# The older batch's softmax output, split in two around the last half's score transpose

## The chip, the cores and the metric

The kernel runs on one core of a Trainium2 chip. The metric is the device time of one execution in microseconds (us). Engines are named as in the profile: PE is TensorE's matmul, PEld its weight load, DVE is VectorE, ACT is ScalarE, POOL is GpSimd, SP is SyncE.

## What is computed

Two cross-attention layers, one after the other, on 16 batches of 512 tokens of width 256, with a context of 64 rows for each batch. The first layer looks at three context rows around an index for each token, with 16 heads. The second layer is the one whose end the change touches:

```python
q = gelu(x @ Wq + bq)            # x: [16, 512, 256], output of the first layer
k = gelu(ctx @ Wk + bk)          # [16, 64, 256]
v = gelu(ctx @ Wv + bv)
w = softmax(einsum('bqp,bnp->bqn', q, k), axis=-1)
out = einsum('bqn,bnp->bqp', w, v) @ Wf + bf
x = out + x                      # residual
y = (x - mean(x)) * rsqrt(var(x) + 1e-5) * ln_gamma + ln_beta
```

The kernel folds Wf and bf into the values ahead of time (tile vfd), so that for each batch the output is softmax weights times vfd, added to x, then a layer norm over the 256 columns.

## The kernel before

Each engine has its own program, written out by hand, and semaphores order them. A loop of 17 steps runs the batches as a pipeline: in each step different batches are at different stages. When the loop is over, a hand-written tail finishes the last two batches: OLD (number 14) and LAST (number 15). LAST goes through the tail in two halves of 256 tokens (h = 0 and 1), so that its two halves can follow each other through the engines.

The tail's last part, after the matmuls of LAST's queries, does this for LAST's half h: scores of 64 keys against 256 tokens (half_score, L910); a copy of them to SBUF on DVE (half_scores_move, L1518); a transpose to token rows on PE (half_score_rows, L924); the row maxima on DVE (half_maxima, L1522); two exponentials with row sums on ACT (half_exp, L1202); their scaling on DVE (half_exp_weights, L1527 and L1529); a transpose back on PE (half_exps_transposed, L928); a copy to SBUF on ACT (half_copy_exps, L1207); and the output matmuls (half_output, L934), which add to x' in PSUM. x' gets there by four transposes (half_back, L919). Two batch-norm-statistics instructions on DVE (final_stats, L1538) read each result.

OLD's softmax is one stage ahead: its scaled exponentials are transposed (exps_transposed, L818), copied to eT by DVE (copy_exps, L1514), and its output (function output, L826) is four matmuls that add to OLD's x' in PSUM banks 6 and 7. Its x' was put there earlier.

These four matmuls contract over 64 keys. The keys of eT stand in two halves of the partitions: tokens of row tiles 0 and 1 have theirs on partitions 0 to 63 and their result in bank 6, those of row tiles 2 and 3 on partitions 64 to 127 and bank 7. The order of the four in output alternates between the halves:

```python
for u in range(2):
    for h in range(2):
        half = slice(h * K, (h + 1) * K)
        i = mm(rows_out(2 * h + u), eT[half, u, :], vfd[half, n, :], ...)
i.then_inc(z_mm, 1)
```

Each fp32 matmul call is two MATMUL instructions in the trace: output has 4 calls and 8 instructions.

DVE's program at this place is: copy_exps(OLD), half_scores_move(1), half_maxima(1), half_exp_weights(0), final_stats(0, 0), half_exp_weights(1), final_stats(0, 1), final_parts(0, 0), final_stats(1, 0), final_stats(1, 1), final_parts(1, 1), and then the normalisation. The first argument of final_stats is the batch (0 for OLD, 1 for LAST), the second the half. An engine goes through its program in order. ACT's program here is: half_gelu(1), the load of the Exp table (L1139), half_exp(0), half_exp(1), half_copy_exps(0), half_copy_exps(1), final_normalise.

Of the kernel before, what the change touches and what calls it, by code (L numbers as in the profile page):

```python
# [5 lines left out]
B, T, D, K, H = 16, 512, 256, 64, 16  # L6
# [18 lines left out]
def xattn_pair(nc: bass.Bass, xT, x, ctx, ctxT, idx, vectors, wq0T, wk0T, wv0T, wo0T,  # L25
# [9 lines left out]
    with es:  # L35
        def sb(name, shape, dt=f32):
            return es.enter_context(nc.sbuf_tensor(name, shape, dt))

        def sem(name):
            return es.enter_context(nc.semaphore(name))  # L40
# [16 lines left out]
        vfd = sb("vfd", [P, B, D])  # L57
# [35 lines left out]
        eT = sb("eT", [P, 2, P])  # L93
# [14 lines left out]
        def rows(t):  # L108
# [48 lines left out]
        eT_mm, eT_ready, z_mm = map(sem, ("eT_mm", "eT_ready", "z_mm"))  # L157
        stats_ready, parts_ready, gap_ready, mean_ready, var_ready, rstd_ready, nbias_ready = map(sem, (
            "stats_ready", "parts_ready", "gap_ready", "mean_ready", "var_ready", "rstd_ready", "nbias_ready"))
        twice_ready = sem("twice_ready")  # L160
        pair_ready, last_pair = sem("pair_ready"), sem("last_pair")
        kvs_zero = [sem(f"kvs_zero_{r}") for r in range(2)]
        kvs_in = [sem(f"kvs_in_{r}") for r in range(2)]
# [10 lines left out]
        def out_rows(j, at=0, cols=D):  # L174

            at += (j % 2) * D
            return ps[:, 6 + j // 2, at:at + cols]
# [20 lines left out]
        OLD = B - 2  # L198
# [11 lines left out]
        def half_out(h, i, at=0, cols=D):  # L210
            return ps[:, HALF_OUT[h][i], at:at + cols]
# [297 lines left out]
        def _(pe):  # L509
            mm = nc.tensor.matmul  # L510
# [19 lines left out]
            def product(o, hi, lo, m_hi, m_lo, start, stop, done=None):  # L530

                mm(o, hi, m_hi, start=start, stop=False)  # L532
                mm(o, lo, m_hi, start=False, stop=False)  # L533
                last = mm(o, hi, m_lo, start=False, stop=stop)  # L534
                if stop and done is not None:
                    last.then_inc(done, 1)
                return last
# [30 lines left out]
            def weight(name, c, e):  # L568
                return (t[name][:, c, e * P:(e + 1) * P] for t in (w_hi, w_lo))
# [245 lines left out]
            def exps_transposed(n, bank):  # L815
                pe.wait_ge(enf_ready, n + 1)
                for pair in range(2):
                    i = nc.tensor.transpose(ps[:, bank, (2 + pair) * P:(3 + pair) * P], tile_pair(enf, pair), ident)  # L818
                i.then_inc(eT_mm, 1)

            def output(n, rows_out):
                pe.wait_ge(eT_ready, n + 1)
# [3 lines that stand above are left out]
                        i = mm(rows_out(2 * h + u), eT[half, u, :], vfd[half, n, :], start=False, stop=True, skip_group_check=True)  # L826
                i.then_inc(z_mm, 1)

            def old_project():
                pe.wait_ge(oh_ready, 2 * OLD + 2)  # L830
                pe.wait_ge(ol_ready, 2 * OLD + 2)
                for i in (1, 0):
                    for c in range(DC):
                        product(ps[:, O0_BANKS[i], :], *weight("o0", c, i), o_hi[:, c, :], o_lo[:, c, :], c == 0, c == DC - 1, xp_mm)
# [71 lines left out]
            def half_score(h):  # L906
                pe.wait_ge(half_q1, 2 * h + 2)
                for c in range(DC):
                    for i in range(2):
                        t = mm(ps[i * K:(i + 1) * K, HALF_SC[h], 0:P], k1T[:, c, LAST * K:(LAST + 1) * K],  # L910
                               q1T_last[:, c, (2 * h + i) * P:(2 * h + i + 1) * P], start=(c == 0), stop=(c == DC - 1))
                t.then_inc(half_scT, 1)

            def half_back(h):
                if h == 0:
                    pe.wait_ge(zn_ready, 2 * (OLD - 1) + 2)
                for i in range(2):
                    for c in range(DC):
                        mm(half_out(h, i, c * P, P), xpT_last[:, c, (2 * h + i) * P:(2 * h + i + 1) * P], ident,  # L919
                           is_transpose=True, start=(c == 0), stop=False, skip_group_check=True)  # L920

            def half_score_rows(h):
                pe.wait_ge(half_scT_cp, h + 1)
                nc.tensor.transpose(ps[:, HALF_SC[h], P:2 * P], scT_last[:, h, :], ident).then_inc(half_sc, 1)  # L924

            def half_exps_transposed(h):
                pe.wait_ge(half_enf, h + 1)
                nc.tensor.transpose(ps[:, HALF_SC[h], 2 * P:3 * P], tile_pair(enf_last, h), ident).then_inc(half_eT_mm, 1)  # L928
# [11 lines left out]
            output(OLD - 1, out_rows)  # L940
            picked_values(LAST, UP, 4)
            old_project()
            pe.wait_ge(wn_ready, LAST + 1)
            picked_values(LAST, DOWN, 0)
# [20 lines left out]
            half_score_rows(0)  # L965
            exps_transposed(OLD, OLD_SC)
            half_score(1)
            half_back(0)
            half_score_rows(1)
            output(OLD, out_rows)  # L970
            half_exps_transposed(0)
            half_back(1)
            half_output(0)
# [272 lines left out]
        def _(dve):  # L1246
# [284 lines left out]

            def final_stats(m, h):
                if m == 0:
                    dve.wait_ge(z_mm, OLD + 1)
                else:
                    dve.wait_ge(half_z, h + 1)
                for i in range(2):
                    last = V.bn_stats(fin_stats_t[:, m, 2 * h + i, :], out_rows(2 * h + i) if m == 0 else half_out(h, i))  # L1538
                last.then_inc(fin_stats, 1)
# [60 lines left out]
            half_maxima(1)  # L1600
            half_exp_weights(0)
            final_stats(0, 0)
            half_exp_weights(1)
            final_stats(0, 1)
            final_parts(0, 0)
            final_stats(1, 0)
            final_stats(1, 1)
            final_parts(1, 1)
# [45 lines left out]
```

## Time and profile before

| what | us |
|---|---|
| median of 3 runs (lowest, highest) | 340.69 (340.58, 340.76) |
| the profiled execution | 340.69 |
| its span, first to last instruction | 338.9 |
| PE busy in the span | 324.2 (96%) |
| DVE busy in the span | 287.2 (85%) |
| ACT busy in the span | 250.3 (74%) |

The table shows averages over the whole span; the stage of the change is its last 14 us, and has to be read by itself. Times in the rows below are counted from the span's start. The end of a PE instruction is modelled: a 256-column fp32 pass that shows as 0.38 us frees the array for the next one after 0.21 to 0.22 us.

### The profile page before, as it was taken

Reading aid. Unit: us, or ns where it says so; the run is one execution under the profiler, and the core shown is the slowest. Engines: PE = TensorE matmul, PEld = TensorE weight load, DVE = VectorE, ACT = ScalarE, POOL = GpSimd, SP = SyncE. Lnnn points to the kernel's source line nnn. Section 1 sums busy time; section 2 is a strip of 40 time slices with the busy share of each in tenths; the row PEclk is TensorE's granted clock in tenths of the full one; section 3 lists DMA queues with packets and bytes.
Section 4 is the critical chain, followed back from the end, with each engine's and each line's share of the span. In section 5 each row is a group of like instructions: output and inputs, shape, how many; then the busy total and the mean of one; then the engine's idle time right before and its main releaser. Section 6 shows DMA issues by size and latency. Waiting matters only on the chain.

```text
span 338.9 us, 5711 instructions
## 1 busy us (share of the span) xinstructions
PE 324.2 (96%) x1914; PEld 238.9 (70%) x1914; DVE 287.2 (85%) x456; ACT 250.3 (74%) x598; POOL 231.9 (68%) x233
## 2 busy tenths in 40 slices
PE   8999999999999999999999999999999999999980
PEld 3675778868686878676768687777778686867750
DVE  2789598888888888898989989898888888889766
ACT  4798523587878796969696969697888878785752
POOL 4416170246979696979888797979797979765414
PEclk9999999999999999999999999999999999999996
DMA  7986735934343433426161717162525343110103
GB/s 233 390 263 192 199 113 125 253 90 132 86 181 98 162 118 132 148 95 185 65 215 62 218 62 214 67 202 78 190 88 166 100 147 100 50 62 0 64 0 124
DMA packets 30268, 46.34 MB, mean 137 GB/s; under 512 B 2400, under 2 KB 16736, under 8 KB 30240
## 3 DMA queue, kind: packets, MB, share of 16 engines
q1 hardware_dynamic: 27264, 37.86, 36.9%
q0 software_dynamic: 2016, 7.34, 5.3%
q10 hardware_dynamic: 960, 0.79, 0.7%
q8 instruction: 15, 0.25, 0.3%
q14 instruction: 13, 0.11, 0.1%
HBM read 25.14 MB, written 8.39 MB: 99 GB/s over the span
## 4 chain that ended last, share of the span: by engine, by line
PE 79%; DVE 11%; ACT 5%; DMA 2%; issue 2%; ACTq 0%; DVEq 0%
PE ps L532 12%; PE ps L533 12%; PE ps L534 12%; PE ps L583 7%; PE ps L610 6%; PE ps L577 6%; PE ps L782 4%; PE ps L668 4%; PE ps L703 4%; PE ps L749 4%; DMA vfd<-wv0T 2%; PE ps L564 2%; PE ps L673 1%; PE ps L792 1%; DVE kv L1261 1%
## 5 line engine op out<-in xcount | busy, mean ns | idle before, releaser
L1297 DVE TENSOR_TENSOR qkp<-ps,bufs 128x1024 f32<-128x1024 f32 x48 | 56.0, 1218 | 9.5 <-ACT bufs L1039 8.1
L443 POOL TENSOR_TENSOR bufs<-bufs,lng_twice 128x1024 f32<-128x1024 f32 x14 | 33.7, 2409 | 26.7 <-ACT bufs L1078 24.6
L432 POOL TENSOR_TENSOR qkp<-qkp 128x1024 f32<-128x1024 f32 x15 | 36.0, 2398 | 21.6 <-DVE qkp L1308 21.6
L389 POOL TENSOR_TENSOR x_lo<-x_ring,x_hi 128x1024 fp32r<-128x1024 f32 x16 | 38.2, 2388 | 8.1 <-ACT x_hi L1035 8.1
L1116 ACT ACTIVATE xp_hi<-bufs 128x512 fp32r<-128x512 f32 x28 | 17.7, 632 | 31.9 <-DVE bufs L1385 31.9
L1308 DVE TENSOR_TENSOR qkp<-ps,wn 128x1024 f32<-128x1024 f32 x31 | 37.6, 1214 | 3.8 <-PE ps L583 3.8
L448 POOL TENSOR_TENSOR bufs<-bufs,lnb_row 128x1024 f32<-128x1024 f32 x14 | 33.5, 2396 | 0.1
L1039 ACT ACTIVATE bufs<-ps 128x512 f32<-128x512 f32 x32 | 19.2, 602 | 14.3 <-PE ps L534 14.3
L532 PE MATMUL ps<-x_hi,wh_q 128*128 128x512 f32 x64 | 26.6, 416 | 0.1
L1046 ACT ACTIVATE bufs<-bufs 128x256 f32<-128x256 f32 x64 | 25.6, 407 | 0.0
L1078 ACT ACTIVATE bufs<-ps,nbias,half_rstd 128x256 f32<-128x256 f32 x52 | 25.2, 566 | 0.4
L533 PE MATMUL ps<-x_hi,wl_q 128*128 128x512 f32 x64 | 25.2, 393 | 0.0
L534 PE MATMUL ps<-x_lo,wh_q 128*128 128x512 f32 x64 | 25.0, 390 | 0.0
L427 POOL TENSOR_SCALAR onehot<-idx_ring,cst 128x512 fp32r<-128x512 int32 x15 | 24.0, 1600 | 0.6
L532 PE MATMUL ps<-xp_hi,wh_q 128*128 128x512 f32 x60 | 23.8, 397 | 0.1
L610 PE MATMUL ps<-qkp,cst 128*32 128x384 f32 x256 | 24.0, 492 | 0.0
L534 PE MATMUL ps<-xp_lo,wh_q 128*128 128x512 f32 x60 | 23.5, 391 | 0.0
L532 PE MATMUL ps<-o_hi,wh_o 128*128 128x512 f32 x60 | 23.5, 391 | 0.0
L533 PE MATMUL ps<-xp_hi,wl_q 128*128 128x512 f32 x60 | 23.4, 390 | 0.0
L533 PE MATMUL ps<-o_hi,wl_o 128*128 128x512 f32 x60 | 23.4, 389 | 0.0
L534 PE MATMUL ps<-o_lo,wh_o 128*128 128x512 f32 x60 | 23.4, 389 | 0.0
L1385 DVE TENSOR_TENSOR bufs<-ps,x_ring 128x512 f32<-128x512 f32 x28 | 19.2, 686 | 3.5 <-PE ps L534 3.5
(257 smaller groups left out, 921.0 us busy)
## 6 DMA issues: line engine op xcount, KB each, us to landing
x_ring<-xT SPq DMA_DIRECT2D x16, 512.0 KB, 3.5
bufs<-x SPq DMA_DIRECT2D x16, 512.0 KB, 5.0
out<-bufs POOLq DMA_DIRECT2D x14, 512.0 KB, 3.3
idx_ring<-idx SPq DMA_DIRECT2D x16, 256.0 KB, 3.8
wkv_lo<-kv SPq DMA_DIRECT2D x32, 126.0 KB
kvs<-kv SPq DMA_DIRECT2D x30, 126.0 KB
vfd<-bufs SPq DMA_DIRECT2D x8, 256.0 KB, 4.7
qkp<-ctxT SPq DMA_DIRECT2D x2, 512.0 KB, 6.6
```

What stands on the lines that cost most here:

```text
L389: G.tensor_tensor(x_lo[:, :, :], x_ring[:, e % RING, :, :], f32_view(x_hi[:, :, :]), ALU.subtract).then_inc(xl_ready, 2)
L432: G.tensor_tensor(att[:, 1, :, :], att[:, 0, :, :], att[:, 1, :, :], ALU.add).then_inc(pair_ready, 1)
L443: G.tensor_tensor(zo, zn, lng_twice[:, :].unsqueeze(1).broadcast_to([P, TT, D]), ALU.mult).then_inc(zg_ready, 1)
L448: G.tensor_tensor(zo, zo, lnb_row[:, :].unsqueeze(1).broadcast_to([P, TT, D]), ALU.add).then_inc(zo_ready, 1)
L532: mm(o, hi, m_hi, start=start, stop=False)
L533: mm(o, lo, m_hi, start=False, stop=False)
L534: last = mm(o, hi, m_lo, start=False, stop=stop)
L610: i = mm(ps[32 * j:32 * j + 32, 0, 0:SHIFTS * P].rearrange("p (s t) -> p s t", s=SHIFTS), sum_sel[:, g, :], qk[:, :, g, j * P:(j + 1) * P] ...
L1046: A(x_rows[:, j, :], x_rows[:, j, :], ACT.Square, scale=FLOOR_SCALE, accum_out=floor[:, a % 2, j:j + 1]).then_inc(floor_ready, 1)
L1078: i = A(zn[:, j, :], out_rows(j), ACT.Identity, bias=nbias[:, j:j + 1], scale=half_rstd[:, j:j + 1])
L1297: V.tensor_tensor(qk[:, s, :, :], ps[:, bank0:bank0 + 2, :], q0, ALU.mult).then_inc(qk_ready, 1)
L1308: V.tensor_tensor(dst.rearrange("p a (h d) -> p (a h) d", d=HD), picked(bank0).rearrange("p a (h d) -> p (a h) d", d=HD), wn[:, s, :, :].r ...
```

## The change

PE's program is put in another order, and a second semaphore is added. OLD's output of four matmuls becomes two parts of two, one for each half h. Part 0 goes right behind LAST's half_score(1), in front of the transpose half_score_rows(1); part 1 goes right behind that transpose. half_back(0), which stood between half_score(1) and half_score_rows(1), goes behind part 1. final_stats(0, h) waits for the part of its half in place of the whole output. The order of instructions on the other engines stays, and so do the number of matmuls and their operands.

PE before: half_score(1), half_back(0), half_score_rows(1), output(OLD), half_exps_transposed(0), half_back(1), half_output(0), half_exps_transposed(1), half_output(1).

PE after: half_score(1), old_output(0), half_score_rows(1), old_output(1), half_back(0), half_exps_transposed(0), half_back(1), half_output(0), half_exps_transposed(1), half_output(1).

```diff
+        old_z = sem("old_z")
...
+            def old_output(h):
+                pe.wait_ge(eT_ready, OLD + 1)
+                keys = slice(h * K, (h + 1) * K)
+                for u in range(2):
+                    i = mm(out_rows(2 * h + u), eT[keys, u, :], vfd[keys, OLD, :], start=False, stop=True, skip_group_check=True)
+                i.then_inc(old_z, 1)
+
...
             half_score(1)
+            old_output(0)
+            half_score_rows(1)
+            old_output(1)
             half_back(0)
-            half_score_rows(1)
-            output(OLD, out_rows)
             half_exps_transposed(0)
...
             def final_stats(m, h):
                 if m == 0:
-                    dve.wait_ge(z_mm, OLD + 1)
+                    dve.wait_ge(old_z, h + 1)
                 else:
                     dve.wait_ge(half_z, h + 1)
```

## Rows read from the trace of the kernel before

**Rows 1.** The page's line of PE's granted clock, in 40 slices, tenths of full.
```profile
PEclk9999999999999999999999999999999999999996
```

**Rows 2.** Chain of waits that ended last: start us, us, engine, tile and line.
```profile
324.80 1.28 ACT L1139
...
326.30 0.60 ACT ps L1202 x4
...
326.92 0.18 DVE rsum_last L1527
...
327.12 0.29 DVE enf_last L1529
327.41 0.68 DVE fin_stats_t L1538 x2
...
329.77 1.35 DVE fin_stats_t L1538 x4
```

**Rows 3.** Timeline, 322 to 340 us, PE and PEld: start, us, engine, line, operation.
```profile
324.84 0.66 PE L910 MATMUL ps<-bufs,k1T 128*64 128x128 f32 x8 [0.36 <-ACT bufs L1196]
325.42 0.42 PEld L919 LDWEIGHTS ps<-cst,bufs 128*128 128x128 f32 x4 [0.17 <-issue]
325.43 0.65 PE L919 MATMUL ps<-cst,bufs 128*128 128x128 f32 x4
...
325.92 0.30 PE L924 MATMUL ps<-cst,scT_last 128*128 128x128 f32 x1
...
326.15 1.13 PE L826 MATMUL ps<-vfd,eT 64*128 64x256 f32 x8
...
327.47 0.33 PE L928 MATMUL ps<-cst,enf_last 128*128 128x128 f32 x1 [0.19 <-DVE enf_last L1529]
...
328.17 0.70 PE L934 MATMUL ps<-vfd,eT_last 64*128 64x256 f32 x4
...
328.80 0.33 PE L928 MATMUL ps<-cst,enf_last 128*128 128x128 f32 x1
...
329.49 0.70 PE L934 MATMUL ps<-vfd,eT_last 64*128 64x256 f32 x4 [0.37 <-ACT eT_last L1207]
```

**Rows 4.** Timeline, PE, windows of 0.04 us between starts: output, then full-array final_values.
```profile
326.47 0.38 PE L826 MATMUL ps<-vfd,eT 64*128 64x256 f32 x2
...
326.68 0.38 PE L826 MATMUL ps<-vfd,eT 64*128 64x256 f32 x2
...
52.01 0.38 PE L564 MATMUL ps<-wf_raw,bufs 128*128 128x256 f32 x1
...
52.23 0.38 PE L564 MATMUL ps<-wf_raw,bufs 128*128 128x256 f32 x1
```

**Rows 5.** Timeline, 303.3 to 305 us: the batch before's output, and what follows.
```profile
303.44 1.13 PE L826 MATMUL ps<-vfd,eT 64*128 64x256 f32 x8 [0.71 <-ACT eT L1163]
...
304.50 0.53 PEld L583 LDWEIGHTS ps<-wkv_lo,onehot 128*128 128x128 f32 x4 [0.33 <-issue]
```

**Rows 6.** Timeline, 322 to 340 us and narrower, DVE and ACT around the change.
```profile
324.52 0.43 DVE L1514 COPY eT<-ps 128x256 f32<-128x256 f32 x1
...
325.54 0.29 DVE L1518 COPY scT_last<-ps 128x128 f32<-128x128 f32 x1 [0.60 <-PE ps L910]
...
326.25 0.29 DVE L1522 TENSOR_REDUCE nmax_last<-ps 128x2 f32<-128x128 f32 x1 [0.42 <-PE ps L924]
...
327.33 0.76 DVE L1538 BATCH_NORM_STATS2 fin_stats_t<-ps 128x6 f32<-128x256 f32 x2
...
327.83 0.28 ACT L1207 ACTIVATE eT_last<-ps 128x128 f32<-128x128 f32 x1 [0.35 <-PE ps L928]
...
328.19 0.29 DVE L1529 TENSOR_TENSOR enf_last<-ps,rsum_last 128x128 f32<-128x128 f32 x1
328.40 0.75 DVE L1538 BATCH_NORM_STATS2 fin_stats_t<-ps 128x6 f32<-128x256 f32 x2
...
330.36 0.42 DVE L1538 BATCH_NORM_STATS2 fin_stats_t<-ps 128x6 f32<-128x256 f32 x1
```

## The prediction

> **What bounds the kernel now.** The change sits in the last 14 us, so I read the chain of waits from its end backwards first. Behind the Gelus of LAST's second half the chain goes to ACT's load of the Exp table, which ends at 326.08, then through half_exp(0) to DVE at 326.92 [rows 2]. From there it stays on DVE: reciprocal, half_exp_weights(0), final_stats(0, 0), half_exp_weights(1), final_stats(0, 1), final_stats(1, ...) and the normalisation. No PE instruction stands in it after LAST's scores. So although PE is busy nearly all of the span, in this stretch it only feeds DVE.
>
> Second I read the timeline of the same stretch for the slack that PE has. (a) final_stats(0, 0) waits for output(OLD), which ends at 326.15 + 1.13 = 327.28 [rows 3]; it starts at 327.33, 0.21 behind the start of half_exp_weights(0)'s product at 327.12 [rows 2, 6]. final_stats(0, 1), which waits for nothing on PE, starts 328.40 - 328.19 = 0.21 behind its own product [rows 6]. The wait that the change loosens therefore costs nothing now. (b) half_exps_transposed(0) on PE waits for DVE and starts at 327.47 [rows 3]. output's shape is followed by a full-array load 0.07 before its modelled end (303.44 + 1.13 = 304.57 against 304.50 [rows 5]), so PE was free from 327.21 and stood idle 0.26. (c) LAST's output for half 1 ends at 329.49 + 0.70 = 330.19 [rows 3]; a result of PE reaches DVE 0.03 to 0.04 later (326.22 to 326.25 [rows 3, 6]), so the third of the four final_stats(1, ...) could start at 330.23, and starts at 330.36 [rows 6]. Slack 0.13.
>
> PE's clock is full in every slice up to the last, in which PE ends [rows 1]; nothing in the change alters that.
>
> **The price of half an output.** The eight instructions of output take 1.13 us, and the narrow windows show how: they start two by two, one for each half of the partitions, and the pairs are 326.68 - 326.47 = 0.21 apart [rows 4]. A full-array pass of the same 256 fp32 columns also takes 52.23 - 52.01 = 0.22 [rows 4]. So a pass costs 0.215 whatever part of the array it uses, and the four calls took the time of two because two halves ran beside each other. old_output(h) puts both of its calls on the same half. Its four instructions are the chain that one half of output goes through already: 0.32 to the second start, 0.215 to each of the next two, 0.38 for the last, 1.13 in all. Two such parts take 1.13 twice, with a full-array transpose between them, where one output took 1.13 once. No row shows the half alone. The lower bound is 0.70, the four instructions of half_output, which alternate [rows 3]; the upper bound is 1.40, two calls that each pay 0.70. I take 1.13, as every row of the same chain has it.
>
> **The change part by part.** I follow PE from the load at 325.42 that comes behind half_score(1) [rows 3]. eT is ready then (324.52 + 0.43 = 324.95 [rows 6]), so the new wait in front of old_output(0) is empty, and half_score_rows(1), queued behind it, is late by matmuls alone.
>
> 1. old_output(0): 325.42 to 326.55. Next load 0.07 earlier, 326.48.
> 2. half_score_rows(1): its data are ready since 325.83 [rows 6]. With its load in the open it takes 0.33 as L928 does [rows 3]: 326.48 to 326.81. Before, it ended at 326.22 [rows 3]. It is 0.59 late.
> 3. old_output(1): 326.74 to 327.87.
> 4. half_back(0): from 327.80; its four take 0.65, and the last starts 0.38 in [rows 3]: 328.18.
> 5. half_exps_transposed(0), with its load hidden behind these: starts 0.11 on at 328.29, ends 0.27 later at 328.56, against 327.47 + 0.33 = 327.80. It is 0.76 late.
> 6. From here the same steps follow each other as before: copy on ACT (0.28, then PE), half_back(1) meanwhile, half_output(0), the transpose and copy of half 1, half_output(1) [rows 3, 6]. half_output(0) ends at 328.87 + 0.76 = 329.63, half_output(1) at 330.19 + 0.76 = 330.95.
>
> In one line: PE gets 1.08 more to do in front of half_exps_transposed(0) (one half output of 1.06 to its handover, and the added changes of shape). Idle time of 0.26 covers some, and the hidden load 0.06.
>
> On DVE two things follow from this. half_maxima(1) goes from 326.25 to 326.85, and stands in front of half_exp_weights(0), which was released by ACT at 326.92 [rows 2, 6]. It frees DVE some 0.21 to 0.22 after its start, at 327.06: the chain is 0.14 late there. half_exp(1) on ACT gets its maxima at 327.14, needs some 0.70 with the reads of its sums, and is done by 327.9; DVE wants it at 327.41 + 0.68 + 0.14 = 328.23 [rows 2], so this is covered. final_stats(0, 0) and (0, 1) find OLD's parts done at 326.55 and 327.87, ahead of 327.47 and 328.54. final_stats(1, 0) would start at 329.69 + 0.14 = 329.83, and half_output(0) is there at 329.63 + 0.04. The third instruction of final_stats(1, ...) waits for half_output(1) until 330.95 + 0.04 = 330.99, where it started at 330.36: **0.63 to 0.64 late**, which swallows the 0.14. Everything behind it (statistics, the power on POOL, normalisation, the last write) hangs on this instruction. No DMA is moved, and no queue of SP or POOL gets another order.
>
> Sum: 340.69 + 0.64 = 341.33. The profiled execution is 340.69, the median of the runs, so nothing has to be converted; 1.8 us of it lie outside the span.
>
> **A rule weighed against the rows.** After a change of array shape the next load starts 0.07 to 0.08 before the modelled end of the last matmul: 325.50 to 325.42 and 304.57 to 304.50 [rows 3, 5]. The Trainium skill, TensorEngine Tiling (Array Packing), section Key Properties, says that changing the tiling mode drains TensorE. Taken as a wait for the modelled end it would add 0.07 at each of the two changes that are new, and 341.33 would become 341.48. The rows speak against that reading here, and I go by them.
>
> **The rivals.**
>
> Nothing changes (chance 0.13). The two parts use different halves and banks, as the calls of output do; if they still overlapped across the transpose, or a half alone took 0.70, PE would be done with half_back(0) at about 327.5 and the other work would keep its times: 340.69, between 340.58 and 340.8. For it speaks that the pairs of [rows 4] run beside each other; against it that the full-array transpose stands between the parts in PE's order. The Trainium skill, TensorEngine Tiling (Array Packing), section Key Properties, says of different tiles that they can execute loads and matmuls in parallel, which would be this case if nothing stood between.
>
> Slower by clearly more (chance 0.13). The place is the second call within each part: if it doesn't stream behind the first but starts anew, each part costs 1.40. That is 0.27 more twice: 341.33 + 0.54 = 341.87. It decides from 0.02 more for each part on, since 341.37 is 0.2% above 340.69. For it speaks that no row has two calls of one half without the other half beside them; against it the even 0.21 of [rows 4].
>
> Waits for the drain (chance 0.06): 341.48, as above.
>
> Faster (chance 0.02). It would need final_stats(0, 0) to be held by PE now and to start earlier after. By (a) at most 0.05 could come from that: 340.64, which is no difference. Over 0.2% faster I see nothing that could give it.
>
> **How the numbers follow.** The forecast has 0.66 at 341.33, with its own spread from 341.1 to 341.55, as each handover may be off by a few hundredths. The range of eight in ten goes from 340.7 to 341.8: it leaves out the lower part of "nothing changes" and most of the 1.40 case. A measurement can tell about 0.2%, that is 0.68 us: faster is below 340.01, slower above 341.37. The forecast stands just inside. About a third of its 0.66 lies above 341.37, which with 0.13 and 0.05 of the drain case gives 0.40 for slower; 0.58 for the same, 0.02 for faster.
>
> **What would show it.** In the profile after: old_output(0) with four instructions spread over 1.13, not 0.70; half_score_rows(1) at about 326.5; half_exps_transposed(0) behind half_back(0) without idle time, near 328.3; a wait of DVE's L1538 for L934 of half a microsecond where there was none; the normalisation late by the same amount. The prediction is wrong if the parts last 0.70, if half_exps_transposed(0) still waits for DVE, or if DVE's final_stats(1, 1) doesn't wait.

## The result, and the profile after

The changed kernel takes 341.38 us (median of 20 runs, 341.12 to 341.89) against 340.71 (20 runs, 340.51 to 341.20): a ratio of 1.0018, interval 1.0012 to 1.0024. The forecast was 341.33. The interval leaves out 1, so the changed kernel is slower. Whether it is slower by more than the 0.2% that the prediction took as its bound stays open, as the interval holds 1.0020.

Its profiled run took 341.60, with a span of 339.8. This run was already 0.23 late before the first changed instruction: half_score(1) starts at 325.07, and at 324.84 in the profile before [rows 3]. So times are compared below as distances from one point that lies ahead of the change and on the chain: ACT's load of the Exp table (start 324.80 before [rows 2]). PE's clock is as before [rows 1]:

```profile
PEclk9999999999999999999999999999999999999997
```

The chain of waits of the changed kernel (start us, us, engine, tile, line), to be held against [rows 2]:

```profile
325.07 0.66 PE ps L918 x8
325.73 1.06 PE ps L834 x4
326.78 0.26 PE ps L932
327.04 1.06 PE ps L834 x4
328.10 0.59 PE ps L927 x4
328.69 0.11 PE ps L936
328.80 0.44 PE ps L927 x4
329.23 0.63 PE ps L942 x4
...
330.16 0.29 ACT eT_last L1216
...
330.49 0.73 PE ps L942 x4
...
331.24 0.77 DVE fin_stats_t L1547 x2
```

Before, the chain went through ACT's Exp table and from 326.92 on through DVE alone. Now it goes through PE without a break from half_score(1) over both parts of OLD's output (L834), half_back(0) (L927) and half_exps_transposed(0) (L936) to half_output(0) and half_exps_transposed(1). One copy on ACT (L1216) follows, then half_output(1) (L942), and the chain comes to DVE only at the third of LAST's statistics. In this stretch PE has taken the bound from DVE.

The timeline of the changed kernel in the same stretch, all engines (start, us, engine, line, operation; what ended an idle time in brackets):

```profile
325.03 1.28 ACT L1148 ACT_TABLE_LOAD   x1
...
325.66 1.13 PE L834 MATMUL ps<-vfd,eT 64*128 64x256 f32 x4
325.77 0.29 DVE L1527 COPY scT_last<-ps 128x128 f32<-128x128 f32 x1 [0.60 <-PE ps L918]
...
326.71 0.33 PE L932 MATMUL ps<-cst,scT_last 128*128 128x128 f32 x1
...
326.97 1.13 PE L834 MATMUL ps<-vfd,eT 64*128 64x256 f32 x4
327.08 0.29 DVE L1531 TENSOR_REDUCE nmax_last<-ps 128x2 f32<-128x128 f32 x1 [1.01 <-PE ps L932]
327.29 0.15 DVE L1536 RECIPROCAL rsum_last<-ssum_last 128x2 f32<-128x2 f32 x1
...
327.48 0.29 DVE L1538 TENSOR_TENSOR enf_last<-ps,rsum_last 128x128 f32<-128x128 f32 x1
...
327.68 0.75 DVE L1547 BATCH_NORM_STATS2 fin_stats_t<-ps 128x6 f32<-128x256 f32 x2
...
328.03 0.66 PE L927 MATMUL ps<-cst,bufs 128*128 128x128 f32 x4
...
328.52 0.27 PE L936 MATMUL ps<-cst,enf_last 128*128 128x128 f32 x1
...
330.03 0.76 DVE L1547 BATCH_NORM_STATS2 fin_stats_t<-ps 128x6 f32<-128x256 f32 x2
...
330.49 0.70 PE L942 MATMUL ps<-vfd,eT_last 64*128 64x256 f32 x4 [0.37 <-ACT eT_last L1216]
331.24 0.76 DVE L1547 BATCH_NORM_STATS2 fin_stats_t<-ps 128x6 f32<-128x256 f32 x2 [0.46 <-PE ps L942]
```

Two narrow windows inside old_output(0), 326.36 to 326.40 and 326.58 to 326.70, show one instruction each, where narrow windows of the whole output before showed two [rows 4]:

```profile
326.19 0.38 PE L834 MATMUL ps<-vfd,eT 64*128 64x256 f32 x1
...
326.41 0.38 PE L834 MATMUL ps<-vfd,eT 64*128 64x256 f32 x1
```

Four instructions of one half take the 1.13 us that eight took before [rows 3]. The transpose between the parts had its data from DVE at 325.77 + 0.29 = 326.06, well ahead of its start at 326.71, so it stood behind old_output(0) and not behind DVE. half_exps_transposed(0) no longer waits for DVE, and the last two statistics wait 0.46 for half_output(1), where DVE went from the second to the third without a gap before. The third statistic starts 331.24 - 325.03 = 6.21 behind the table load, and did so 330.36 - 324.80 = 5.56 behind it before [rows 2, 6]. That is 0.65, and the medians differ by 0.67.

### The profile page after: what moved, and what is told of

Same layout as the page of the kernel before. It is cut to its first block, busy times and chain, and to the rows that moved or that the text cites. A ratio compares the mean times of both kernels' runs of the same rounds, so it can differ in the third digit from the quotient of the medians.

```text
span 339.8 us, 5711 instructions
## 1 busy us (share of the span) xinstructions
PE 325.8 (96%) x1914; PEld 239.9 (71%) x1914; DVE 287.2 (85%) x456; ACT 250.2 (74%) x598; POOL 232.3 (68%) x233
## 4 chain that ended last, share of the span: by engine, by line
PE 83%; DVE 10%; ACT 4%; issue 2%; DVEq 0%; ACTq 0%
PE ps L533 12%; PE ps L534 12%; PE ps L535 12%; PE ps L584 7%; PE ps L611 6%; PE ps L578 6%; PE ps L783 4%; PE ps L669 4%; PE ps L704 4%; PE ps L750 4%; PE ps L618 2%; PE ps L565 2%; PE ps L674 1%; PE ps L793 1%; DVE kv L1270 1%
```

## The experiments

In all of them every part of the computation is done. One table goes ahead; the runs follow. The third statistic is the third instruction of LAST's final_stats, on which the rest hangs. The distance is from the start of the Exp table's load, from the timelines. Ratios are to the kernel before, run on the same chip beside it. Three more kernels, further down, move the table load itself and are counted from another point.

| kernel | third statistic, us behind the table load | against before | ratio (95% interval) |
|---|---|---|---|
| before | 5.56 | | |
| changed | 6.21 | +0.65 | 1.0018 (1.0012 to 1.0024) |
| e1_pairs | 5.54 | -0.02 | 0.9997 (0.9988 to 1.0006) |
| e2_grouped | 5.55 | -0.01 | 0.9999 (0.9990 to 1.0008) |
| e3_whole | 5.62 | +0.06 | 1.0000 (0.9992 to 1.0009) |
| e4_back_early | 5.78 | +0.22 | 1.0010 (1.0001 to 1.0019) |
| e6_adjacent | 5.69 | +0.13 | 0.9998 (0.9989 to 1.0006) |

### The same order, with calls of both halves in each part

```diff
             def old_output(h):
                 pe.wait_ge(eT_ready, OLD + 1)
-                keys = slice(h * K, (h + 1) * K)
-                for u in range(2):
-                    i = mm(out_rows(2 * h + u), eT[keys, u, :], vfd[keys, OLD, :], ...)
+                u = h
+                for g in range(2):
+                    keys = slice(g * K, (g + 1) * K)
+                    i = mm(out_rows(2 * g + u), eT[keys, u, :], vfd[keys, OLD, :], ...)
                 i.then_inc(old_z, 1)
...
-                    dve.wait_ge(old_z, h + 1)
+                    dve.wait_ge(old_z, 2)
```

> The changed kernel in its own order, with one difference: each of the two parts of OLD's output takes one matmul call of each key half in place of two calls of the same half, and final_stats waits for both parts. Theory (two calls of one half pass through the array one after the other, each part 1.13 us): each part now takes 0.70, half_score_rows(1) ends 0.16 later than in the kernel before, PE is through with half_back(0) by about 327.45 on the time axis of the profile before, the transpose behind it is released by DVE again, and the time is that of the kernel before, 340.7 us (340.6 to 340.9). Rival (the order itself costs: two changes of array shape more, half_score_rows(1) and half_back(0) later): the time stays with the changed kernel, 341.2 to 341.4.

340.60 us (before 340.71 on the same chip): the loss is gone. The timeline:

```profile
324.72 1.28 ACT L1149 ACT_TABLE_LOAD   x1
...
325.34 0.70 PE L835 MATMUL ps<-vfd,eT 64*128 64x256 f32 x4
...
325.97 0.33 PE L933 MATMUL ps<-cst,scT_last 128*128 128x128 f32 x1
...
326.23 0.70 PE L835 MATMUL ps<-vfd,eT 64*128 64x256 f32 x4
...
327.38 0.33 PE L937 MATMUL ps<-cst,enf_last 128*128 128x128 f32 x1
```

The number of matmuls, the order of the steps and the changes of array shape are those of the changed kernel. Only which half a call uses is different, and with it that final_stats(0, 0) waits for both parts. Each part takes 0.70 in place of 1.13. So the loss isn't the order, and isn't the two added changes of shape: it is the two calls of one half, one behind the other.

### The split alone, both parts side by side behind the transpose

```diff
-            old_output(0)
+            half_back(0)
             half_score_rows(1)
+            old_output(0)
             old_output(1)
-            half_back(0)
```

> The order of the kernel before (half_back(0), half_score_rows(1), then OLD's output), with the split alone: both calls of half 0 and then both calls of half 1, one behind the other, each half with its own semaphore for final_stats. Theory (PE starts its matmuls in order, and two calls of one half pass one after the other): the eight instructions take 0.32 + 6 x 0.215 + 0.38 = about 1.8 us less one pass's overlap where the second half begins, 1.78 in place of 1.13; half_exps_transposed(0) ends 0.39 later, DVE's slack takes 0.13, and the time is 340.71 + 0.26 = 340.97 (340.85 to 341.1). Rival (the array overlaps different halves whatever the order of the calls): 1.13 us as before, and 340.7.

340.68 us (before 340.71): no loss, and my theory of that expectation fell. (Its terms add up to 1.99 and not to 1.8; the 1.78 is what is left when the overlap of one pass is taken off.) The timeline, and two windows of 0.02 to 0.03 us between the starts:

```profile
326.34 1.14 PE L834 MATMUL ps<-vfd,eT 64*128 64x256 f32 x8
...
326.66 0.39 PE L834 MATMUL ps<-vfd,eT 64*128 64x256 f32 x2
...
326.88 0.39 PE L834 MATMUL ps<-vfd,eT 64*128 64x256 f32 x2
```

The eight instructions take 1.14 us and start two by two, 0.22 apart, although in the program all four of half 0 stand ahead of all four of half 1. The two instructions that raise old_z, the last of each half, are the last pair in the trace. So each pair is one of each half, and the array ran the second part beside the first without being given alternating calls. So grouping the calls by half costs nothing by itself; what the changed kernel adds is the transpose between the groups.

### Both parts side by side, ahead of the transpose

```diff
             old_output(0)
-            half_score_rows(1)
             old_output(1)
+            half_score_rows(1)
             half_back(0)
```

> The changed kernel with its two parts put side by side: half_score(1), old_output(0), old_output(1), half_score_rows(1), half_back(0). Each part still holds both calls of one half; only the full-array transpose no longer stands between them. Theory formed on the run with the parts side by side behind the transpose (the array runs the two halves beside each other as long as no full-array instruction stands between them): eight instructions in 1.13 us, PE free for half_exps_transposed(0) before DVE releases it. half_score_rows(1) is as late as in the changed kernel (0.59), so the maxima hold DVE's softmax weights up by 0.14 and the time is 340.71 + 0.14 = 340.85 (340.75 to 340.95). Rival (each part costs 1.13 wherever it stands): 341.4. Second rival (the late maxima cost nothing): 340.7.

341.13 us against 341.10 of the kernel before on this chip. The interval of the ratio (0.9989 to 1.0006) holds both 0 and the 0.14 of the theory, so the time doesn't part them; the timeline does:

```profile
324.62 1.28 ACT L1148 ACT_TABLE_LOAD   x1
...
325.24 1.14 PE L834 MATMUL ps<-vfd,eT 64*128 64x256 f32 x8
...
326.68 0.29 DVE L1531 TENSOR_REDUCE nmax_last<-ps 128x2 f32<-128x128 f32 x1 [1.03 <-PE ps L932]
326.89 0.15 DVE L1536 RECIPROCAL rsum_last<-ssum_last 128x2 f32<-128x2 f32 x1
```

At the very place where the changed kernel has old_output(0), both parts together take 1.14. The late maxima hold DVE's reciprocal up: it starts 2.27 behind the table load, and 326.92 - 324.80 = 2.12 before [rows 2]. That 0.15 is what is left of the change if the parts stand together; the third statistic is 0.13 late. The rival "1.13 each wherever it stands" is out.

### half_back(0) moved as the change moves it, nothing split

```diff
             half_score(1)
-            half_back(0)
             half_score_rows(1)
             output(OLD, out_rows)
+            half_back(0)
             half_exps_transposed(0)
```

> The kernel before with half_back(0) moved behind OLD's whole output: half_score(1), half_score_rows(1), the output with alternating halves, half_back(0). This moves the transposes as the change does, and splits nothing. Theory: PE waits about 0.4 us for DVE's copy of the scores with nothing in between, then output as before, then half_back(0); half_exps_transposed(0) ends 0.17 later than in the kernel before, 0.13 of it is covered by DVE's slack: 340.75 (340.65 to 340.9). Rival (moving half_back(0) behind the output is what costs, by half_exps_transposed(0) queued behind it): 341.2 or more.

340.73 us (before 340.71). Moving the four transposes behind the output costs 0.06 at the third statistic, though PE now stands idle for 0.39 in front of half_score_rows(1):

```profile
325.82 0.33 PE L924 MATMUL ps<-cst,scT_last 128*128 128x128 f32 x1 [0.39 <-DVE scT_last L1518]
...
327.63 0.27 PE L928 MATMUL ps<-cst,enf_last 128*128 128x128 f32 x1
```

half_exps_transposed(0) no longer waits for DVE and ends 327.63 + 0.27 - 324.73 = 3.17 behind the table load, against 3.00 before [rows 2, 3]. So the move was worth 0.43 on PE: its idle time of 0.26 took up the larger part, and DVE's slack of 0.13 in front of the third statistic took up most of the 0.17 that was left.

### The changed kernel, with half_back(0) in PE's idle time

```diff
+            half_back(0)
             half_score(1)
             old_output(0)
             half_score_rows(1)
             old_output(1)
-            half_back(0)
```

> The changed kernel with half_back(0) put ahead of half_score(1), where PE waits 0.36 us for ACT's Gelu; the split output stays. Theory (the end is set by PE's work between half_score(1) and half_exps_transposed(0), by way of half_output(1) and DVE's third final_stats of LAST): half_score(1) is 0.11 later, half_exps_transposed(0) ends 0.32 earlier than in the changed kernel, and the time is 341.38 - 0.32 = 341.06 (340.9 to 341.2). Rival (the loss comes from half_score_rows(1) and the maxima on DVE, which stand in front of the softmax weights): these are 0.11 later still, so 341.4 to 341.5.

340.93 us (before 340.71, changed 341.38). 0.45 is back where 0.32 was expected: half_score(1) starts 0.04 behind the table load, as in the changed kernel, and is not 0.11 later.

```profile
324.89 1.28 ACT L1148 ACT_TABLE_LOAD   x1
...
324.93 0.66 PE L918 MATMUL ps<-bufs,k1T 128*64 128x128 f32 x8
...
325.52 1.13 PE L834 MATMUL ps<-vfd,eT 64*128 64x256 f32 x4
...
326.58 0.33 PE L932 MATMUL ps<-cst,scT_last 128*128 128x128 f32 x1
...
326.84 1.13 PE L834 MATMUL ps<-vfd,eT 64*128 64x256 f32 x4
...
327.90 0.33 PE L936 MATMUL ps<-cst,enf_last 128*128 128x128 f32 x1
```

The parts still take 1.13 each and the maxima are as late as in the changed kernel. What has gone from between half_score(1) and half_exps_transposed(0) on PE is half_back(0): the transpose ends 327.90 + 0.33 - 324.89 = 3.34 behind the table load in place of 3.76, 0.42 earlier, and the third statistic followed by 0.43. So the end hangs on PE's work between half_score(1) and that transpose, and the late maxima aren't the loss.

### How far the tail can be moved

Three kernels look at PE's slack from the other side. The first moves one step in the kernel before:

```diff
-            half_score(0)
             half_queries_low(1)
+            half_score(0)
             half_score_rows(0)
```

> The kernel before with half_score(0) moved behind half_queries_low(1), and nothing else: a look at how far PE's slack of the tail goes. The chain before the tail's end runs through half_queries_low(1), half_gelu(1) on ACT and the Exp table. Theory: half_gelu(1) starts 0.37 earlier (its low remainder from POOL is there at 323.0 on the axis of the profile before), ACT's exponentials as well, but half_scores_move(0) and the copies on DVE come later, half_score_rows(1) by about 0.2, and OLD's output behind it ends only then, so that half_exps_transposed(0) gains 0.05 at most and the time is 340.65 (340.5 to 340.75): PE has become the bound. Rival (ACT and DVE alone set the end): 340.35.

341.49 us against 341.10: a ratio of 1.0012 (1.0004 to 1.0021), slower, where I expected a small gain. half_gelu(1) does come earlier (counted from the start of half_queries_high(1), the table load behind it starts at 324.99 - 322.22 = 2.77, and at 324.80 - 321.67 = 3.13 in the profile before), but OLD's output ends so much later that a wait shows which was empty before:

```profile
327.11 1.13 PE L826 MATMUL ps<-vfd,eT 64*128 64x256 f32 x8
...
328.29 0.76 DVE L1538 BATCH_NORM_STATS2 fin_stats_t<-ps 128x6 f32<-128x256 f32 x2 [0.39 <-PE ps L826]
```

This instruction starts 328.29 - 322.22 = 6.07 behind half_queries_high(1), against 327.33 - 321.67 = 5.66 before: 0.41 late, where the medians differ by 0.39. I had followed half_exps_transposed(0) and left this wait of DVE out. It is the wait that the change loosens, and it costs something here, where PE is late. The second kernel is e1_pairs with PE's steps put where PE waits (the transpose of OLD's exponentials ahead of half_queries_low(1), half_score(0) and half_back(0) behind it):

> The run with alternating halves (each part one call of each half around half_score_rows(1)), and PE's idle time used: the transpose of OLD's exponentials ahead of half_queries_low(1), where PE waits for POOL, half_score(0) behind half_queries_low(1), half_back(0) ahead of half_score_rows(0), where PE waits for DVE; on DVE copy_exps(OLD) ahead of half_scores_move(0). Theory: half_gelu(1) and the Exp table come 0.37 earlier, and PE is done with OLD's output before half_exps_transposed(0) wants it, so that the whole tail moves up: 340.71 - 0.37 = 340.34 (340.2 to 340.5). Rival (PE stays the bound, as in the run with half_score(0) alone moved): 340.6 to 340.7.

341.15 against 341.10, a ratio of 0.9999 (0.9990 to 1.0008): no gain. The table load does come earlier (324.88 - 322.10 = 2.78 behind half_queries_high(1), against 3.13 before), but the maxima are late and hold up the reciprocal:

```profile
324.88 1.28 ACT L1149 ACT_TABLE_LOAD   x1
...
325.46 0.66 PE L919 MATMUL ps<-bufs,k1T 128*64 128x128 f32 x8
...
326.68 0.33 PE L933 MATMUL ps<-cst,scT_last 128*128 128x128 f32 x1
...
327.05 0.29 DVE L1532 TENSOR_REDUCE nmax_last<-ps 128x2 f32<-128x128 f32 x1 [0.59 <-PE ps L933]
327.25 0.15 DVE L1537 RECIPROCAL rsum_last<-ssum_last 128x2 f32<-128x2 f32 x1
```

The maxima start 327.05 - 324.88 = 2.17 behind the table load, against 326.25 - 324.80 = 1.45 before [rows 2, 6]. Most of this 0.72 is half_score(1): PE comes to it only after half_score(0), half_back(0) and half_score_rows(0), and it starts 325.46 - 324.88 = 0.58 behind the load, against 0.04 before [rows 2, 3]. The other 0.18 falls to the part of the output in front of half_score_rows(1).

The third leaves the output whole and puts both score transposes ahead of it:

```diff
+            exps_transposed(OLD, OLD_SC)
+            half_queries_low(1)
             half_score(0)
-            half_queries_low(1)
+            half_score(1)
             half_score_rows(0)
-            exps_transposed(OLD, OLD_SC)
-            half_score(1)
             half_back(0)
             half_score_rows(1)
             output(OLD, out_rows)
```

On DVE copy_exps(OLD), both score moves and both maxima follow each other.

> The kernel before, OLD's output whole, with PE's order of the tail laid out by what waits: the transpose of OLD's exponentials ahead of half_queries_low(1), then half_queries_low(1), half_score(0), half_score(1), half_score_rows(0), half_back(0), half_score_rows(1), the output; on DVE copy_exps(OLD), both score moves, both maxima. Theory: half_gelu(1) and the Exp table on ACT come 0.35 earlier, as in the run e7_best, but half_score_rows(1) is no longer behind a part of the output, so both maxima are through before ACT's sums, the reciprocal on DVE starts 0.35 earlier than in the kernel before, PE is done with the output just before it is wanted: 0.35 less than the kernel before, a ratio of 0.9990 (0.9985 to 0.9995). Rival (PE's output becomes the bound at once): 0.9998 to 1.0003.

340.89 against 341.06, a ratio of 0.9994 (0.9985 to 1.0003). The time doesn't show a gain over the kernel before for certain. In its profile the reciprocal is again 2.12 behind the table load, as before:

```profile
324.93 1.28 ACT L1139 ACT_TABLE_LOAD   x1
...
326.36 1.14 PE L826 MATMUL ps<-vfd,eT 64*128 64x256 f32 x8
...
327.05 0.17 DVE L1527 RECIPROCAL rsum_last<-ssum_last 128x2 f32<-128x2 f32 x1 [0.29 <-ACT ps L1202]
...
327.25 0.29 DVE L1529 TENSOR_TENSOR enf_last<-ps,rsum_last 128x128 f32<-128x128 f32 x1
...
327.54 0.76 DVE L1538 BATCH_NORM_STATS2 fin_stats_t<-ps 128x6 f32<-128x256 f32 x2
```

It is released by ACT, so the maxima are out of the way. Counted from half_queries_high(1) the third statistic starts at 330.57 - 322.16 = 8.41, and at 330.36 - 321.67 = 8.69 before: 0.28 less in one profile, where the medians differ by 0.17 and the interval includes no change. The table load comes 0.36 earlier (324.93 - 322.16 = 2.77 against 3.13), and 0.08 of that goes in the wait that e5_score_later showed: OLD's output ends at 327.50, and final_stats(0, 0) starts 327.54 - 327.25 = 0.29 behind its product, against 0.21 before [rows 2, 6]. Whether this order beats the kernel before stays open; that it beats the changed one follows from the two ratios, whose intervals don't touch.

## Why the prediction was right

The forecast was 0.64 for the difference, and 0.67 came. Step by step:

- *The wait that is loosened costs nothing.* Held. In the changed kernel final_stats(0, 0) starts 2.65 behind the table load, and 2.53 before [rows 2, 6], though its part of the output was done at 326.79. It starts 327.68 - 327.48 = 0.20 behind the product of half_exp_weights(0), as it did before (0.21). It stands behind half_exp_weights(0) in DVE's program, and an earlier result on PE can't move it up. Where the output is late, the wait does cost (0.39 in e5_score_later, 0.08 in e8_scores_first), so the step holds for this order only.
- *A half of the output costs 1.13.* Held to the hundredth, from a row that didn't show a half alone [rows 3, 4]. The case with 1.40 didn't occur: the second call streams behind the first, 1.13 for four instructions in both parts.
- *Why the parts don't overlap.* The prediction put it on the full-array transpose between the parts, against the rival that halves overlap anyway. e2_grouped and e6_adjacent show it: side by side, on either side of the transpose, both parts take 1.14 together; with the transpose between them, 1.13 each.
- *Handovers.* The load of the next shape came 0.07 to 0.08 ahead of the modelled end again: old_output(0) ends at 325.66 + 1.13 = 326.79, and the transpose behind it starts at 326.71. The rival in which PE waits for the drain, up to the modelled end, didn't occur. (Its time has a slip: 0.07 twice is 0.14, and 341.33 + 0.14 is 341.47.)
- *PE's 1.08 more, less 0.26 of idle time, less 0.06 of a hidden load.* half_exps_transposed(0) was forecast to end 0.76 late. It ends 328.52 + 0.27 - 325.03 = 3.76 behind the table load, and 327.47 + 0.33 - 324.80 = 3.00 before [rows 2, 3].
- *The late maxima delay DVE by 0.14, and the end swallows it.* Held. The maxima start 327.08 - 325.03 = 2.05 behind the table load, against 1.45 before, which is the forecast 0.60 [rows 2, 6]. The reciprocal starts 2.26 behind the table load in place of 2.12, and in e6_adjacent, where this is the only delay left, the third statistic is 0.13 late.
- *The third statistic waits for half_output(1).* Held: a wait of 0.46 where there was none.

In the prediction's own sum nothing that counts was mis-sized: 0.63 to 0.64 for the third statistic, where 0.65 was measured. What was mis-sized is an expectation written later: 0.11 for half_score(1) in e4_back_early, which in fact was not late at all. The theory that fell was also written down after the prediction: that matmuls of the two halves start in the order of the program (e2_grouped). The prediction didn't rest on it.

On the chance: 0.40 was given to slower by over 0.2%, 0.58 to no difference. The bound of 341.37 came from the earlier median of 340.69; from the 340.71 measured beside the changed kernel it is 341.39. The median of 341.38 lies between the two, and the interval of the ratio reaches to both sides of 0.2%. The sum could not have decided that, and on which side the median falls is luck.

## What to carry to other kernels

A wait in a profile is worth loosening only where it ends last: compare the start of the waiting instruction with that of a sister instruction that waits for nothing, and look at what stands ahead of it in its own engine's program. Matmuls that use half of the array's rows are cheap as long as the other half has work without a full-array instruction (here a transpose) between; when a set of them is split around another step, cut it so that each piece uses both halves. And an engine that is off the chain may be so by a quarter of a microsecond only: add up its idle time up to the point where the chain meets it before giving it more to do.

## What the runs showed of the hardware

The two halves of the array's rows did not need alternating calls. With four instructions of one half ahead of four of the other in the program, the profile shows starts two by two, 0.22 apart, and 1.14 us in all (e2_grouped; e6_adjacent has the same 1.14). That an engine goes through its program in order, as said of all of them ahead, thus holds for PE's matmuls within one half here, and not across the two. The Trainium skill, TensorE: Matmul & The Clock Gate, section Step-by-step: what each phase is for, says that matmuls stay in program order and only weight loads are pulled ahead. The trace agrees with this within one half (single starts 0.22 apart in the changed kernel) and differs across the halves, and the measurement decides. The Trainium skill, TensorE: Matmul & The Clock Gate, section Why this matters for your kernels, has matmuls in distinct row groups run at the same time. This is what the trace shows here, for groups of calls as well as for alternating ones; how far ahead in the program a call of the other half may stand, no run here shows.

Two things stay open. In every run each half of the partitions writes a PSUM bank of its own, so the runs don't tell whether it is the half of the array or the bank that two calls of one part have to share. And of full-array instructions only the transpose half_score_rows(1) was put between the parts.
